# Attention and a routed expert layer in one kernel: one block with shared buffers, earlier normalised rows, and an f32 second expert product

## The chip, the cores and the metric

The kernel runs on one core of one Trainium2 chip. The metric is the device time of one execution in microseconds (us). The profile is one execution of the program, recorded by the hardware profiler; its times are microseconds from the start of the span unless ns is written.

## The reference

Two layers over 2048 tokens (32 sequences of 64) of 128 numbers each, all in float32: cross attention with 16 heads, and a mixture of 8 experts of which every token takes two.

```python
def xattn(q, k, v, ...):                       # q = layernorm(x), k = v = ctx
    qh, kh, vh = heads(q @ Wq.T + bq), heads(k @ Wk.T + bk), heads(v @ Wv.T + bv)
    probs = softmax(einsum('bhqd,bhkd->bhqk', qh, kh) / sqrt(8))
    return concat(einsum('bhqk,bhkd->bhqd', probs, vh)) @ Wo.T + bo

def ffn(hidden_states, ...):                   # hidden_states = layernorm(x)
    logits = flat @ router_w.T + router_b
    topk_vals, topk_idx = top_k(logits, 2)
    topk_w = softmax(topk_vals)
    for e in range(8):
        cw = sum(where(topk_idx == e, topk_w, 0.0))
        y = gelu(flat @ w1[e].T + b1[e], approximate=False)     # 128 -> 512
        y = y @ w2[e].T + b2[e]                                 # 512 -> 128
        out = out + y * cw[:, None]
    return layernorm(out + hidden_states, ln_w, ln_b)

x = x + xattn(layernorm(x), ctx, ctx, ...)
x = x + ffn(layernorm(x), ...)
```

## The kernel before, in words

There are two blocks, each with one instruction stream per engine. `attention` runs first, `experts` second; between them every engine waits at a barrier (L89, the end of the first block's buffers).

**Attention** is a software pipeline over 16 pairs of sequences (128 tokens each), written out in 22 steps (`steps`, L228). Step v works on pair v, v-1, ... v-6 at once: in step v TensorE (PE) transposes the normalised rows xh of pair v (L660), makes the scores of pair v (L629 to L631 and L608), the weighted values of pair v-3 (L688), and the output projection of pair v-4 (L719). GpSimd (POOL) normalises: `normalise(v)` (L303) makes xr (L305) and xh (L312) at the start of its step v, so that PE's transpose of step v waits for POOL's step v. Behind it in the same step POOL makes the second layer norm's 1/sigma (L348 to L352), the residual (L316), the low part of an expert weight (`low_part`, L319, L324), and the scatters (`scatter`, L328, L336), of which the table `SCATTERS` (L47) says the step. A scatter is two indirect DMAs that write a pair's 128 rows to their slots in DRAM, one for each chosen expert. Steps 10 to 21 hold one pair's scatters, steps 12 and 16 two pairs'.

VectorE (DVE) and PE count the slots: `largest_two` and `choose` on DVE, `slots_before` on PE (L633), `place` on DVE (L413), in batches of pairs by the table `BATCHES` (L43). Pairs 14 and 15 (`LAST_BATCH`) are counted, placed and scattered in the second block (L956 to L969, L925 to L928).

All 16 expert weight rows (first and second layer of 8 experts, `w_raw`) are loaded in f32 by SyncE (SP), and each is split in an f16 high part by ScalarE (ACT, L580) and an f16 low part by POOL (L324).

**Experts**: when the slots are known DVE works out a table of the first row and the expert of each of 39 tiles of 128 slots (L972 to L1003); SP reads a tile's first row from it (L897) and loads the tile (L898). Again a pipeline in steps, in which PE does in step v: transpose tile v-2 (L1181), first layer of tile v-3 as 4 times 3 f16 products (L1194 to L1196: high by high, high by low, low by high), second layer of tile v-5 as 4 times 3 f16 products (L1209 to L1211). ACT does bias and Gelu of tile v-3 (L1139); DVE splits the transposed tile (L1029, L1031), adds the expert's bias to the residual rows (L1035), splits h in high and low (L1043, L1045), and makes y (L1054), which POOL scatters (L932). Steps 0 to 8 and 39 to 43 are written out; steps 9 to 38 are five turns of a loop of six steps. DVE's x1 + ln_b, four instructions, stands in steps 2 to 5 (L1021).

**The end** loads y back, mixes each token's two rows, normalises and stores (from L900, L1089 and L1144 on).

Of the kernel before, what the change touches and what calls it, by code (L numbers as in the profile page):

```python
# [5 lines left out]
ALU = mybir.AluOpType  # L6
# [6 lines left out]
P = 128  # L13
D = 128
# [15 lines left out]
for width in (D, D, EXPERTS, EXPERTS * EXPERTS, EXPERTS * PAIRS, P, EXPERTS * D, SLOT_TILES, EXPERTS):  # L30
# [12 lines left out]
BATCHES = {8: (0, 1, 2), 10: (3, 4), 12: (5, 6), 14: (7, 8), 15: (9,), 16: (10,), 17: (11,), 18: (12,), 19: (13,)}  # L43
LAST_BATCH = (14, 15)
# [3 lines left out]
            20: (12,), 21: (13,)}  # L48
SLOT_AT = 408
SCALE = float(HD) ** -0.5  # L50
# [34 lines left out]
def attention(nc, x1, xrow, logits, top, top_i, route, consts16, w_hi, w_lo, row_sb, col_sb, b1_sb, x, ctxT, w4, consts, bo, w_ffn,  # L85
              rows, cols, b1, slot_rows, rows_out):

    with ExitStack() as stack:  # L89
# [6 lines left out]
        def sem(name):  # L96
            return stack.enter_context(nc.semaphore(name))

# [27 lines left out]
        chosen, both, placed, pos = route  # L126
# [19 lines left out]
        pT = [sb(f"pT{i}", [P, 4, 256]) for i in range(SLOTS)]  # L146
# [78 lines left out]

        block = stack.enter_context(nc.Block())
# [10 lines left out]
        def _(sp):  # L237
# [36 lines left out]
            sp.wait_ge(bias_in, 16)  # L274

        @block.gpsimd
        def _(pool):
# [61 lines left out]
            def step(v, v0, steady=False):  # L339
                if runs(v0, 0, steady):  # L340
                    normalise(v, v0 % SLOTS, v0 >= SLOTS)
                    if 1 <= v0 < 1 + PAIRS // CHUNK - 1:
                        rstd_of(v0 - 1 + 1)
# [13 lines left out]
                if runs(v0, 4, steady):  # L357
                    low_part(v - 4)
# [9 lines left out]
            rstd_of(0)  # L368
            steps(pool, step)

        @block.vector
        def _(dve):
# [52 lines left out]
            def step(v, v0, steady=False):  # L425
# [34 lines left out]
                if runs(v0, 0, steady):  # L460
# [39 lines left out]
                if v - 1 in BATCHES:  # L500
                    place(BATCH_NO[v - 1], BATCHES[v - 1])
                if 6 <= v < PAIRS + 5:
                    largest_two(v - 6)
# [4 lines left out]
            steps(dve, step)  # L508

        @block.scalar  # L510
        def _(act):
# [32 lines left out]
            def step(v, v0, steady=False):  # L544
# [4 lines left out]
                if runs(v0, 3, steady):  # L549
                    act.wait_ge(t_ps, v - 2)  # L550
                    a.activation(pT[s3][:].rearrange("p g q -> p (g q)"), psT[:].rearrange("p a q -> p (a q)"),  # L551
# [24 lines left out]
                if runs(v0, 3, steady):  # L576
# [8 lines left out]
            steps(act, step)  # L585

        @block.tensor
        def _(pe):
# [44 lines left out]
            def slots_before(v):  # L633
# [8 lines left out]
                if v == PAIRS + 2:  # L642
                    pe.wait_ge(att_ready, PAIRS)
                count_before(t_, psV[:, SLOT_AT:SLOT_AT + len(pairs) * EXPERTS], both[b % 2], before16, ones16, len(pairs)
                             ).then_inc(slot_ps, 1)

            def step(v, v0, steady=False):
# [72 lines left out]
                if runs(v0, 6, steady):  # L720
# [6 lines left out]
                    if v == PAIRS + 5:  # L727
                        pe.wait_ge(placed_ready, len(BATCHES))
# [4 lines left out]
            steps(pe, step)  # L733

def experts(nc, x1, xrow, logits, top, top_i, route, consts16, w_hi, w_lo, row_sb, col_sb, b1_sb, slot_rows, rows_out, y_rows, out):
# [6 lines left out]
    with ExitStack() as stack:  # L743
        def sb(name, shape, dt=F32):
            return stack.enter_context(nc.sbuf_tensor(name, shape, dt))

        def pb(name, shape, dt=F32):
            return stack.enter_context(nc.psum_tensor(name, shape, dt))

        def sem(name):  # L750
            return stack.enter_context(nc.semaphore(name))

        E, U, C = EXPERTS, mybir.dt.uint32, 2 * PAIRS
        ln_w, ln_b, _, upto_e, limits, count, b2_all, count128, _ = (
            row_sb[:, a:b] for a, b in zip(ROW_AT[:-1], ROW_AT[1:]))
        id32 = col_sb[:, 0:P]
        empty_row = col_sb[:, 2 * P + E:2 * P + E + SLOT_TILES]
        chosen, both, placed, pos = route
        last_no = len(BATCHES)
        half = sb("f_half", [P, PAIRS])  # L760
        gap = sb("gap", [P, PAIRS])
        table_load = sb("table_load", [P, 1])
        ratio = sb("ratio", [P, PAIRS])
        denom = sb("denom", [P, PAIRS])
        wt = sb("wt", [P, 2, PAIRS])
        fills = sb("fills", [P, E, PAIRS])
        tiles = sb("tiles", [P, E])
        tiles_upto = sb("tiles_upto", [P, E, E])
        ends = sb("ends", [P, E])
        before16, ones16 = consts16[:, 0, :], consts16[:, 1, :]  # L770
        room = sb("room", [P, E])
        skipped = sb("skipped", [P, SLOT_TILES, E])
        skips = sb("skips", [P, SLOT_TILES])
        first_row = sb("first_row", [P, SLOT_TILES], mybir.dt.int32)
        passed = sb("passed", [P, SLOT_TILES, E])
        e_f = sb("e_f", [P, SLOT_TILES])
        e_min = sb("e_min", [P, SLOT_TILES])
        codes = [sb(f"codes{i}", [P, SLOT_TILES]) for i in range(2)]
        e_code = sb("e_code", [P, CODES], mybir.dt.int32)
        dst = [sb(f"dst{i}", [P, 1], U) for i in range(GROUP)]  # L780
        xg_row = [sb(f"xg_row{i}", [P, ROW]) for i in range(GROUP)]
        xg = [t[:, 0:D] for t in xg_row]
        xg_hi = [sb(f"xg_hi{i}", [P, P], F16) for i in range(3)]
        xg_lo = [sb(f"xg_lo{i}", [P, P], F16) for i in range(3)]
# [63 lines left out]
        def steps(engine, step, end):  # L848

            for v in range(FIRST):  # L850
                step(v, v, 0)
# [434 lines left out]
```

## Time and profile before

| | us |
|---|---|
| median of 3 runs (312.85 to 313.02) | 312.91 |
| the profiled execution | 311.32 |
| its span | 309.3 |
| PE, DVE, ACT, POOL busy | 234.3, 223.1, 151.4, 143.2 |
| mean granted TensorE clock, share of full | 0.837 |

The span is what the trace covers; the execution's own time holds some 2 us around it. A product on PE is in flight longer than it keeps the next one waiting, so its mean duration is no price: the distance between the starts of neighbouring products is. "Issue" is time in which an engine waited for nothing that the profile shows.

### The profile page before, as it was taken

The page shows a single profiled execution, that of the slowest core. Times are in us where ns is not written, and L with a number is a line of the kernel's source. Part 1 is how long each engine was busy: PE and PEld are TensorE (multiplying, and loading weights), DVE is VectorE, ACT ScalarE, POOL GpSimd, SP SyncE. Part 2 cuts the span into 40 slices and gives each one's busy share as a digit, 9 for nine tenths or more (in the row PEclk, how much of TensorE's full clock was granted, in tenths as well). Part 3 has the DMA queues.
Part 4 walks back from the last instruction along what each step waited for, and adds up shares of the span by engine and source line. Part 5 has one row for each costly group of instructions (what it writes and reads, how often), then busy time and mean ns, then how long its engine had stood idle before and what let it go on. Part 6 is the DMA issues. An engine that isn't in the chain of part 4 may idle for free. (4 is left out here: it accounts for less than half of the span.)

```text
span 309.3 us, 7731 instructions
## 1 busy us (share of the span) xinstructions
PE 234.3 (76%) x2112; PEld 174.7 (56%) x2113; DVE 223.1 (72%) x891; ACT 151.4 (49%) x441; POOL 143.2 (46%) x233
## 2 busy tenths in 40 slices
PE   4778999999885998988319478989899897975000
PEld 1656678787774786745213365658686675754000
DVE  4367987979986678674526388887969797974296
ACT  1355677788774675543202143444444353441283
POOL 7265245545778466765634013233324233334063
PEclk9567998799997797887756779997979999999555
DMA  5838865541223000100011101111211111100624
GB/s 139 248 114 323 319 252 200 187 181 46 71 62 97 19 18 19 35 18 19 17 34 34 45 10 53 54 53 34 63 40 51 51 51 47 55 28 34 210 77 129
DMA packets 21035, 27.37 MB, mean 88 GB/s; under 512 B 2848, under 2 KB 16416, under 8 KB 19984
## 3 DMA queue, kind: packets, MB, share of 16 engines
q1 hardware_dynamic: 18448, 22.23, 22.3%
q0 software_dynamic: 2272, 4.67, 4.5%
q10 hardware_dynamic: 288, 0.14, 0.3%
q8 instruction: 13, 0.21, 0.3%
q14 instruction: 14, 0.11, 0.1%
HBM read 12.40 MB, written 14.63 MB: 87 GB/s over the span
## 5 line engine op out<-in xcount | busy, mean ns | idle before, releaser
L1139 ACT ACTIVATE h<-psH,b_now 128x128 f32<-128x128 f32 x156 | 44.6, 369 | 63.1 <-PE psH L1196 63.1
L932 POOL DMA_INDIRECT y_rows<-y,dst x39 | 37.4, 958 | 80.7 <-DVE y L1054 78.2
L1209 PE MATMUL psY<-w_hi,h_hi 128*128 x156 | 36.7, 236 | 3.4 <-issue 1.4
L1194 PE MATMUL psH<-xg_hi,w_hi 128*128 128x128 f16 x156 | 37.3, 239 | 1.3 <-issue 0.6
L1195 PE MATMUL psH<-xg_lo,w_hi 128*128 128x128 f16 x156 | 36.2, 232 | 0.0
L1196 PE MATMUL psH<-xg_hi,w_lo 128*128 128x128 f16 x156 | 36.2, 232 | 0.0
L688 PE MATMUL psV<-vbd,pT 128*128 128x34 f32 x256 | 33.1, 275 | 3.0 <-DVE att L445 1.8
L1211 PE MATMUL psY<-w_hi,h_lo 128*128 x156 | 35.3, 227 | 0.0
L432 DVE TENSOR_REDUCE nmax<-psS 128x8 f16<-128x512 f32 x32 | 21.8, 681 | 18.7 <-PE psS L608 18.5
L1210 PE MATMUL psY<-w_lo,h_hi 128*128 x156 | 35.1, 226 | 0.0
L688 PEld LDWEIGHTS psV<-vbd,pT 128*128 128x128 f32 x256 | 31.4, 194 | 5.5 <-issue 3.0
L336 POOL DMA_INDIRECT slot_rows<-xrow,pos x28 | 28.5, 1018 | 7.4 <-issue 7.4
L1045 DVE TENSOR_TENSOR h_lo<-h,h_hi 128x512 f16<-128x512 f32 x39 | 27.0, 692 | 1.3
L1043 DVE CAST h_hi<-h 128x512 f16<-128x512 f32 x39 | 17.6, 451 | 14.2 <-ACT h L1139 13.6
L551 ACT ACTIVATE pT<-psT 128x1024 f32<-128x1024 f32 x16 | 16.4, 1024 | 16.4 <-PE psT L669 16.4
L1194 PEld LDWEIGHTS psH<-xg_hi,w_hi 128*128 x156 | 15.7, 101 | 13.6 <-issue 7.4
L1181 PE MATMUL psX<-col_sb,xg_row 128*128 128x128 f32 x39 | 12.9, 331 | 13.2 <-issue 6.1
L458 DVE TENSOR_SCALAR qbd<-q_stack,cst 128x512 f16<-128x512 f16 x64 | 20.6, 384 | 2.2 <-ACT q_stack L565 1.9
L1209 PEld LDWEIGHTS psY<-w_hi,h_hi 128*128 128x128 f16 x156 | 15.6, 100 | 11.5 <-issue 8.8
L348 POOL TENSOR_SCALAR nmean<-mv 128x1 f32<-128x1 f32 x16 | 3.2, 198 | 40.5 <-DVE mv L491 40.5
L324 POOL TENSOR_TENSOR w_lo<-w_raw,w_hi 128x512 f16<-128x512 f32 x16 | 18.5, 1156 | 0.0
L1195 PEld LDWEIGHTS psH<-xg_lo,w_hi 128*128 x156 | 16.4, 105 | 0.2
(175 smaller groups left out, 640.0 us busy)
## 6 DMA issues: line engine op xcount, KB each, us to landing
slot_rows<-blank SPq DMA_DIRECT2D x8, 1032.0 KB, 5.6
w_raw<-w_ffn SPq DMA_DIRECT2D x16, 256.0 KB, 3.2
xg_row<-slot_rows SPq DMA_DIRECT2D x39, 64.5 KB, 1.8
y_back<-y_rows SPq DMA_DIRECT2D x4, 512.0 KB, 5.5
x_sb<-x_rows SPq DMA_DIRECT2D x4, 256.0 KB, 3.5
ctx<-ctxT SPq DMA_DIRECT2D x16, 64.0 KB, 2.6
row_sb<-rows SPq DMA_DIRECT2D x1, 827.5 KB, 5.0
out<-x SPq DMA_DIRECT2D x3, 256.0 KB, 2.3
```

The source lines that it names most:

```text
L336: g.indirect_dma_start(slot_rows, bass.IndirectOffsetOnAxis(pos[:, t, i:i + 1], 0), xrow[:, t, i, :], None).then_inc(rows_out, 16)
L432: v_.tensor_reduce(nmax[(v0 - lag) % SLOTS][:, 2 * h:2 * h + 2, 0:4], psS[:, :, 0:256].rearrange("p g (h k) -> p g h k", h=4), AX.X, ALU.m ...
L688: last = t_.matmul(psV[:, P + 34 * hp:P + 34 * hp + 34], pT[s3][:, hp // 2, P * (hp % 2):P * (hp % 2) + P], vbd[s3][:, :, hp, :], start=Tr ...
L932: g.indirect_dma_start(y_rows, bass.IndirectOffsetOnAxis(dst[u % GROUP][:], 0), y[u % 3][:], None).then_inc(y_out[u % 3], 16)
L1045: v_.tensor_tensor(h_lo[r][:], h[r][:], h_hi[r][:], ALU.subtract).then_inc(h_ready, 1)
L1139: last = a.activation(h[r][:, P * c:P * c + P], psH[r][:, P * c:P * c + P], ACT.Gelu, bias=b1_now[r][:, c:c + 1])
L1194: t_.matmul(psH[r][:, f], w1_hi, xg_hi[r][:], start=True, stop=False)
L1195: t_.matmul(psH[r][:, f], w1_hi, xg_lo[r][:], start=False, stop=False)
L1196: last = t_.matmul(psH[r][:, f], w1_lo, xg_hi[r][:], start=False, stop=True)
L1209: t_.matmul(psY[r][:, 0:D], h_hi[r][:, f], w2_hi, start=c == 0, stop=False)
L1210: t_.matmul(psY[r][:, 0:D], h_hi[r][:, f], w2_lo, start=False, stop=False)
L1211: last = t_.matmul(psY[r][:, 0:D], h_lo[r][:, f], w2_hi, start=False, stop=c == FC - 1)
```

## The change

It does these things:

1. The two blocks are one. `experts` no longer opens a block: it takes the attention's buffers (its PSUM tiles are psA, psS, psT, psRq, psRk; y_back lies on the raw first-layer weights, weighted on x_sb, mixed on x_res, normed on blank, scaled on pT) and returns five functions that each engine's stream calls at its end.
2. Pairs 14 and 15 have batches of their own (steps 20 and 21) and are scattered behind step 21. The per-expert totals are counted by PE beside batch 15. PE then runs 16 filler products where it ran 20.
3. SP reads the first rows of the first six tiles before it waits for the last scatter; x1 + ln_b stands on DVE ahead of the tiles.
4. POOL makes xh of pair v+1 in step v (pair 0 ahead of the steps).
5. The second layer of a tile is 4 f32 products (h by the raw f32 weights), so w_hi and w_lo hold 8 weight rows in place of 16, eight casts on ACT and eight subtractions on POOL are gone, and the splits of h on DVE (L1043, L1045) are gone. ACT's Gelu waits for y_ps of the tile that used its buffer last.

```diff
-BATCHES = {8: (0, 1, 2), ..., 19: (13,)}
-LAST_BATCH = (14, 15)
+BATCHES = {8: (0, 1, 2), ..., 19: (13,), 20: (14,), 21: (15,)}
-            20: (12,), 21: (13,)}
+            20: (12,), 21: (13,), 22: (14, 15)}
@@ POOL, attention
             def step(v, v0, steady=False):
-                if runs(v0, 0, steady):
-                    normalise(v, v0 % SLOTS, v0 >= SLOTS)
+                if v + 1 < PAIRS:
+                    normalise(v + 1, (v + 1) % SLOTS, v + 1 >= SLOTS)
...
-                if runs(v0, 4, steady):
+                if 0 <= v - 4 < EXPERTS:
                     low_part(v - 4)
...
             rstd_of(0)
+            normalise(0, 0, False)
             steps(pool, step)
+            for t in SCATTERS[PAIRS + LAST_STAGE]:
+                scatter(t)
+            pool_experts(pool)
@@ DVE, attention
+                if v >= PAIRS + 4:
+                    place(BATCH_NO[v - 1], BATCHES[v - 1])
                 if 3 <= v0:
                     dve.wait_ge(pv_ps, v - 2)
...
             steps(dve, step)
+            place(BATCH_NO[PAIRS + 5], BATCHES[PAIRS + 5])
+            vector_experts(dve)
@@ ACT, attention
-                if runs(v0, 3, steady):
+                if 0 <= v - 3 < EXPERTS:
                     act.wait_ge(wraw_in, 16 * v - 32)
@@ PE, attention
+                if v == PAIRS + 5:
+                    t_.matmul(psV[:, TOTAL_AT:TOTAL_AT + EXPERTS], ones16, both[b % 2][:, 0, :], start=True, stop=False)
+                    t_.matmul(psV[:, TOTAL_AT:TOTAL_AT + EXPERTS], ones16, both[b % 2][:, 1, :], start=False, stop=True)
...
             steps(pe, step)
+            slots_before(PAIRS + 5)
+            for _ in range(GAP_FILL):
+                t_.matmul(psS[:, 0, :], warm[:, 0:P], warm[:], start=True, stop=True)
+            tensor_experts(pe)
@@ SP, experts
             sp.wait_ge(rows_known, 1)
+            ahead = [first_of(t) for t in range(GROUP)]
             sp.wait_ge(rows_out, 16 * 2 * PAIRS)
@@ DVE, experts
+        for k in range(BLOCKS):
+            v_.tensor_tensor(x1[:, quad(k), :], x1[:, quad(k), :], ln_b..., ALU.add).then_inc(x1b_ready, 1)
...
-                    dve.wait_ge(gelu_ready, v - 2)
-                    v_.tensor_copy(h_hi[r][:], h[r][:]).then_inc(hhi_ready, 1)
-                    dve.wait_ge(hhi_ready, v - 2)
-                    v_.tensor_tensor(h_lo[r][:], h[r][:], h_hi[r][:], ALU.subtract).then_inc(h_ready, 1)
@@ PE, experts
-                    pe.wait_ge(h_ready, v - (OUT_LAG - 1))
+                pe.wait_ge(gelu_ready, v - (OUT_LAG - 1))
...
-                        t_.matmul(psY[r][:, 0:D], h_hi[r][:, f], w2_hi, start=c == 0, stop=False)
-                        t_.matmul(psY[r][:, 0:D], h_hi[r][:, f], w2_lo, start=False, stop=False)
-                        last = t_.matmul(psY[r][:, 0:D], h_lo[r][:, f], w2_hi, start=False, stop=c == FC - 1)
+                    last = t_.matmul(psY[r][:, 0:D], h[r][:, f], w2[:, bass.ds(expert, 1), f].rearrange("p a f -> p (a f)"),
+                                     start=c == 0, stop=c == FC - 1)
```

The line numbers of the changed kernel differ by a few from those of the kernel before. How the instructions now stand, at three places:

```order
L1196 REGISTER_ALU
L1196 MATMUL psH<-xg_hi,w_lo 128x128
L1209 ISA
L1209 MATMUL psY<-w_hi,h_hi 128x128
L1210 REGISTER_ALU
L1210 MATMUL psY<-w_lo,h_hi 128x128
L1211 MATMUL psY<-w_hi,h_lo 128x128
L1209 ISA
L1209 MATMUL psY<-w_hi,h_hi 128x128
L1210 REGISTER_ALU
L1210 MATMUL psY<-w_lo,h_hi 128x128
L1211 MATMUL psY<-w_hi,h_lo 128x128
```

And now:

```order
L1191 REGISTER_ALU
L1191 MATMUL psS<-xg_hi,w_lo 128x128
L1202 ISA
L1202 MATMUL psRq<-w_raw,h 128x128
L1202 ISA
L1202 MATMUL psRq<-w_raw,h 128x128
```

Three products and two sequencer instructions became one product and one sequencer instruction, four times a tile.

POOL, in the attention, from the four scatters of step 12 (pairs 2 and 3) to the next pair's xh and the second norm's three instructions. Before:

```order
L316 TENSOR_TENSOR x_res<-x_sb,bvo 128x128
L324 TENSOR_TENSOR w_lo<-w_raw,w_hi 128x512
L336 DMA slot_rows<-xrow,pos 17280x129 x4
L305 TENSOR_TENSOR xr<-x_sb,rstd 128x128
L312 TENSOR_TENSOR xh<-xr,nmr 128x128
L348 TENSOR_SCALAR nmean_2<-mv_2 128x1
```

And now:

```order
L350 TENSOR_TENSOR x_res<-x_sb,bvo 128x128
L370 DMA slot_rows<-xrow,pos 17280x129 x4
L339 TENSOR_TENSOR xr<-x_sb,rstd 128x128
L346 TENSOR_TENSOR xh<-xr,nmr 128x128
L382 TENSOR_SCALAR nmean_2<-mv_2 128x1
```

The rows look alike, but the xh behind the four scatters was pair 13's before and is pair 14's now; pair 13's stands a step earlier, and the subtraction for w_lo is gone from this step on.

SP, at the start of the experts, where the tiles' first rows are read (TENSOR_LOAD) and the first tiles loaded. Now:

```order
L921 TENSOR_LOAD first_row
L921 ISA x2
L929 ISA
L929 DMA xg_row<-slot_rows 128x129
L929 ISA
L929 DMA xg_row<-slot_rows 128x129
L929 ISA
L929 DMA xg_row<-slot_rows 128x129
```

Six such reads now stand in a row, of which the first line above is the last, and the first six loads follow without a read between them; before, each load had its read right ahead of it.

## Rows read from the trace of the kernel before

**Rows 1.** The page, its first line.

```profile
span 309.3 us, 7731 instructions
```

**Rows 2.** Busy time by window; us, each engine's busy us, granted clock, DMA share, GB/s.

```profile
172.70:191.20 18.50, 13.47 (x128) 10.96 (x128) 14.56 (x44) 7.37 (x30) 2.86 (x3) 0.82 0.15 38
191.20:272.30 81.10, 73.12 (x751) 54.69 (x751) 67.19 (x211) 37.21 (x150) 28.78 (x30) 0.96 0.17 49
```

**Rows 3.** The chain of waits in the tiles' loop; start us, us, what.

```profile
204.67 0.06 PE psH L1195
...
206.64 1.14 issue
...
247.03 0.23 PE psY L1209
248.12 0.17 PE psX L1181
248.30 0.23 PE psH L1194
249.42 0.23 PE psY L1209
```

**Rows 4.** Instructions in order of time, PE, attention; start us, us, engine line op.

```profile
82.69 0.39 PE L630 MATMUL psA<-ctx,w 128*128 128x128 f32 x2
82.91 0.39 PE L631 MATMUL psA<-w,ctx 128*128 128x128 f32 x2
83.24 0.40 PE L682 MATMUL psRq<-id,nmax 128*32 128x128 f16 x4
...
101.57 0.63 PE L630 MATMUL psA<-ctx,w 128*128 128x128 f32 x2
102.00 0.64 PE L631 MATMUL psA<-w,ctx 128*128 128x128 f32 x2
```

**Rows 5.** Groups of instructions by line, DVE; busy us, mean ns, idle before.

```profile
L1045 DVE TENSOR_TENSOR h_lo<-h,h_hi 128x512 f16<-128x512 f32 x39 | 27.0, 692 | 1.3
L1043 DVE CAST h_hi<-h 128x512 f16<-128x512 f32 x39 | 17.6, 451 | 14.2 <-ACT h L1139 13.6
```

**Rows 6.** Instructions in order of time, steps 11 to 14 of the attention.

```profile
80.69 0.30 PE L660 MATMUL psA<-cst,xh 128*128 128x128 f32 x1 [0.76 <-POOL xh L312]
...
97.39 0.40 POOL L312 TENSOR_TENSOR xh<-xr,nmr 128x128 f32<-128x128 f32 x1
...
97.93 0.45 PE L660 MATMUL psA<-cst,xh 128*128 128x128 f32 x1 [3.19 <-POOL xh L312]
...
103.38 0.69 DVE L432 TENSOR_REDUCE nmax<-psS 128x8 f16<-128x512 f32 x1 [5.10 <-PE psS L608]
...
106.53 0.47 PE L660 MATMUL psA<-cst,xh 128*128 128x128 f32 x1
```

**Rows 7.** Instructions in order of time, from the attention's end to the first tile.

```profile
155.82 0.17 DVE L481 TENSOR_TENSOR logits<-psV,row_sb 128x8 f32<-128x8 f32 x1 [0.47 <-PE psV L729]
157.18 0.96 POOL L336 DMA_INDIRECT slot_rows<-xrow,pos  x1 [0.30 <-issue]
161.14 0.17 DVE L957 MAX8 top<-logits 128x8 f32<-128x8 f32 x1 [5.15 <-PEq L89]
162.69 0.28 DVE L972 TENSOR_TENSOR fills<-psX,row_sb 128x128 f32<-128x128 f32 x1
165.46 0.20 DVE L991 SCALAR_TENSOR_TENSOR first_row<-skips,row_sb 128x39 int32<-128x39 f32 x1
172.72 0.33 PE L1181 MATMUL psX<-col_sb,xg_row 128*128 128x128 f32 x1 [3.29 <-DMA xg_row<-slot_rows]
```

**Rows 8.** The chain of waits over the same stretch.

```profile
167.36 2.46 DMA slot_rows<-xrow,pos
169.89 0.47 SPq L897
170.89 0.35 SPq L898
```

More of the change, by code:

```diff
@@ L82, in slot_numbers, with xattn_moe_kernel @@
         return nc.vector.tensor_reduce(pos[:, pairs[0]:pairs[-1] + 1, :], placed[:, 0:len(pairs)], AX.X, ALU.add)
[L85 to L86 removed]
+def xattn_moe_kernel(nc, x, ctxT, w4, consts, bo, w_ffn, rows, cols, b1, out):
     with ExitStack() as stack:
@@ new lines, in sb, with sem @@
+    def sb(name, shape, dt=F32):
+        return stack.enter_context(nc.sbuf_tensor(name, shape, dt))
+    def sem(name):
+        return stack.enter_context(nc.semaphore(name))
+    E, U, C = EXPERTS, mybir.dt.uint32, 2 * PAIRS
+    ln_w, ln_b, _, upto_e, limits, count, b2_all, count128, _ = (
+        row_sb[:, a:b] for a, b in zip(ROW_AT[:-1], ROW_AT[1:]))
+    id32 = col_sb[:, 0:P]
+    empty_row = col_sb[:, 2 * P + E:2 * P + E + SLOT_TILES]
+    half = sb("f_half", [P, PAIRS])
+    gap = sb("gap", [P, PAIRS])
@@ new lines, in experts @@
+    h = [sb(f"h{i}", [P, FC * P]) for i in range(3)]
+    y = [sb(f"y{i}", [P, D]) for i in range(3)]
+    oraw = sb("oraw", [P, PAIRS, 6])
+    omv = sb("omv", [P, PAIRS, 2])
+    oveps = sb("oveps", [P, PAIRS])
+    orstd = sb("orstd", [P, PAIRS])
+    onmean = sb("onmean", [P, PAIRS])
+    onmr = sb("onmr", [P, PAIRS])
+    half_set = sem("half_set")
+    table = sem("table")
+    gap_ready = sem("gap_ready")
+    ratio_ready = sem("ratio_ready")
+    rows_known = sem("rows_known")
+    tab_ready = sem("tab_ready")
@@ new lines, in steps, with runs, first_coded @@
+    def steps(engine, step, end):
+        for v in range(FIRST):
+            step(v, v, 0)
+        with engine.Fori(0, (LAST - FIRST) // GROUP) as i:
+            for k in range(GROUP):
+                step(i * GROUP + (FIRST + k), FIRST + k, i)
+        for v in range(LAST, end):
+            step(v, v, 0)
+    def runs(v0, lag):
+        return FIRST <= v0 < FIRST + GROUP or 0 <= v0 - lag < SLOT_TILES
+    def first_coded(v0):
+        first = v0 - (v0 - FIRST) % GROUP - OUT_LAG
+        return first if FIRST <= v0 < LAST else min(max(first, 0), CODES - 1)
@@ new lines, in tensor, with step @@
+    def tensor(pe):
+        t_ = nc.tensor
+        pe.wait_ge(tab_ready, 1)
+        pe.wait_ge(w2_in, 16 * PAIRS)
+        code = [0]
+        def step(v, v0, i):
+            if asks(v0):
+                code[0] = coded(t_, v, v0)
+            if runs(v0, 2):
+                r = (v0 - 2) % 3
+                r = (v0 - 2) % GROUP
+                pe.wait_ge(xg_in[r], (i + (v0 - 2) // GROUP) * 16 + 16)
+                if v0 > 2:
+                    pe.wait_ge(xg_ready, v - 2)
+                t_.transpose(psX[:, 0:P], xg[r], id32).then_inc(xg_ps, 1)
+            if runs(v0, 3):
@@ L1242 @@
+        steps(pe, step, SLOT_TILES + OUT_LAG)
+    return sync, gpsimd, vector, scalar, tensor
 def kernel(**inputs):
```

763 lines of the change are left out of this document (333 added, 430 removed).

## The prediction

> **What bounds the kernel now.** I read the busy time by window first, to cut the span of 309.3 us [rows 1] into the attention (to 156), the passage to the experts (to 172.7), the tiles (to 281.9) and the end (27.4, which the change leaves as it is). Then I read the chain of waits in each part, and the instructions in order of time where it turns.
>
> The tiles: seven steps take 18.5 us, five turns of the six-step loop 81.1, so 16.22 a turn; PE is busy 73.1 of the 81.1 and DVE 67.2 [rows 2]. PE's own step is read where nothing holds it: 247.03 to 248.12 is a second layer (1.09), 0.18 the transpose, 248.30 to 249.42 a first layer (1.12), in all 2.39 [rows 3]. Six are 14.3, and at the loop's edge PE stands for 1.14 [rows 3]: 15.5. The other 0.7 of a turn is PE and DVE waiting for each other in turn, since DVE has 1.14 of splitting h in each tile [rows 5].
>
> The attention: most steps take about 7 us, with PE and DVE both nearly full. The exception is where POOL's scatters stand ahead of xh. Step 11 waits 0.76 for xh, step 12 about as much, and step 13 waits 3.19, from before 95 to 97.93, behind four scatters [rows 6]. After that wait the products run at half distance per time (0.43 in place of 0.22 for an f32 product [rows 4]), that is, at 1.2 GHz in place of 2.4 GHz: the granted clock fell after PE had stood still. DVE therefore waits 5.10 us [rows 6].
>
> The passage: the last logits are there at 155.99, the last scatter of the first block is issued at 158.14, and the second block's first instruction starts at 161.14, after a barrier. Pair 14's and 15's scatters come last, the last landing 2.46 after its start at 167.36; SP reads a first row and issues the load at 170.89, and the first transpose starts at 172.72 [rows 7, 8].
>
> **The change part by part**, against the profiled execution's 311.32 us, which lies 1.6 under the median of 312.91; I put the difference on the median.
>
> *xh one pair ahead.* The waits of steps 11 and 12 are each at most 0.8, but DVE is without a gap there, so of those 1.6 I count 0.6. In step 13 the transpose can start when the values are copied, at about 94.8: 3.1 earlier, and with the clock full the scores come 2.2 earlier still, so DVE's 5.10 goes. What is late next is DVE itself, with some 6.9 of work a step: the step from 88.2 to 97.9 took 9.7, the next 8.6. I take 5.5 for all of the attention. Bounds: 2.5 (the clock falls elsewhere, DVE or POOL holds) and 8 (steps 14 and 15 also shrink to 7). POOL's queue holds in every step what it held, with the normalising of pair v+1 in place of v; in step 12 it has some 7.4 of work, of which nothing but the next xh is urgent, and that is now a step ahead. In step 3 xh no longer waits behind the blank buffers' memset, but qbd on DVE is ready no earlier than 24.9 there: nothing counted. The eight casts on ACT lie beside waits of ACT for PE, the eight subtractions on POOL beside its waits for DVE: nothing counted for either.
>
> *The passage.* PE now counts pair 14 ahead of the transpose of pair 15, and so pair 15's logits come some 1.2 later, at 157.2. Two largest and choosing 0.9, PE's counting 0.35, placing 0.6, the gap 0.2: the table starts at 159.3 and has the first rows 2.97 later (162.69 to 165.66 [rows 7]), at 162.3. Then six reads by SP in a row. A read lies between 0.47 (its first part) and 0.82 (169.89 until the load's own set-up; the load is issued at 170.89 [rows 8]); I take 0.65, nearest to what lies between two loads less the issue: 3.9, so 166.2. From the first issue to the first transpose it was 1.83 [rows 7, 8]: 168.0. The other branch, POOL's: 158.14 plus four scatters of 1.26, the last starting at 162.2 and landed 2.46 later, at 164.7; it no longer decides. The barrier's 3.0 is gone, the added wait of PE for placing in steps 20 and 21 lies ahead of DVE's wait for PE and costs under 0.3. So 172.72 becomes 168.0: **4.7 less**, with bounds 3.6 (reads of 0.82) and 6.1 (reads hidden behind the scatters). DVE's four x1 + ln_b (0.68 each) fit in before 168.
>
> *The second layer in f32.* A tile loses 12 f16 products that keep PE 1.09 and gains 4 f32 ones. The trace has f32 products of the same shape back to back at full clock: 82.69 to 82.91 is 0.22, 82.91 to the next line 0.33 [rows 4]. So a layer is 3 times 0.22 and a last 0.28: 0.94. The bounds are 0.88 and 1.2 (each as the dearer distance, should the address by register or the wide weight load not hide). The step is 2.24, a turn 6 times 2.24 and the edge's 1.14: 14.6, where it took 16.22, because DVE's split is gone and with it the 0.7. Five turns: 8.1 less. Against that: at 1.2 GHz an f32 product takes 0.43 (101.57 to 102.00 [rows 4]), while a step of before lost almost nothing to the clock in the loop, which was granted 0.96 of full [rows 2] and took the same time with and without. I leave one such stretch of 3.4 us in the loop, worth 1.2. So the loop gives **6.9**. The five second layers behind it give 0.15 each, 0.8. The first seven steps, 18.5 us with stalls on h's split and x1 + ln_b, become seven steps of 2.24, 15.7: 2.8. The next bound is PE still; DVE has 1.3 a tile left, ACT 1.4, SP's read and load 1.2, and a tile's load, issued when y of six tiles before is made, has two steps (4.5) for 2.9. Gelu's new wait is for a layer that PE finished two steps before.
>
> The rule of the Trainium skill that speaks against this, from FP8 and Floating Point Precision, TensorE Precision Notes, is that true FP32 takes four passes through the array; three f16 products take three. By it the layer would grow by a third of its array time. The rows show that the array is not what the f16 products wait for, as 12 of them at 0.06 would be 0.7 and take 1.09.
>
> **The sum**: 5.5 + 4.7 + 6.9 + 0.8 + 2.8 = 20.7. The profiled execution would come to 290.6, the median to **292.2**.
>
> **Rivals.** *The f32 products don't hide their loads or addresses*: a layer of 1.15. Against it: the run of 0.22; for it: their addresses here come from a register. The loop keeps only the 0.7 a turn, less clock, 2.5; the first steps 1.5; in all 14.2, so 298.7. *The attention keeps its length*, since the clock falls in another place and DVE is full: for it, the clock also falls in steps without a stall; 0.5 in place of 5.5, so 297.2. That would also be how it looks if xh were not really a pair ahead, held by a wait of POOL; its only one, for the transpose two pairs before, passes early. *Four passes against three*: if PE's sequencer is not what spaces the f16 products, three cost 0.06 each, 0.18, against 0.22 to 0.24 [rows 3, 4], and a layer grows by 0.2, 39 times: 8 more, less 3.5 for DVE's share and 2.8 at the start; so the tiles come out 1.7 longer, and with attention and passage the gain is 8.5: 304.4. This is the skill's rule named above as a mechanism of this kernel, and the trace speaks against it. *Slower*: PE's clock stays at 1.2 GHz through the tiles, as it did at the passage. A step is then 0.3 for the transpose, 4 times 0.32 (three f16 at 0.107) and 4 times 0.43: 3.3, or 135 us for 39 with edges, against 109.2, so 26 more, less 10.2: 328.7. It decides from some 19 tiles of the 39 at the low clock; for it, an f32 product doubles in length where the old layer did not; against it, PE has more to do in each step than before and the loop had 0.96.
>
> **How the numbers follow.** The forecast has 0.66, loads that don't hide 0.14, an attention of the old length 0.11, four passes 0.05, the low clock 0.04. The bounds of the three terms together run from 284 (8 in the attention, 6.1 in the passage, 15 in the tiles) to 303 (2.5, 3.6 and 4); the two milder rivals together would give 303.7, just outside. A measurement of this kernel tells 0.2%, some 0.6 us, from no change. Faster by more: 0.95; within: 0.01; slower: 0.04, the low clock.
>
> **What would show it.** PE's transpose of pair 13 should follow its filler within 0.5 us, with no wait for xh from step 2 on; the first tile's transpose should come about 11 us behind the last logits, where it came 16.7 behind them [rows 7], without a barrier; the second layer should take 0.88 to 1.0 from its first product to the next transpose, a loop turn 14.4 to 14.8, with DVE under 60% busy in it. A turn over 15.5 or a layer over 1.1 would make the prediction wrong at its largest term; a first load of SP before 165 or after 168, at its second.

## The result, and the profile after

The changed kernel ran at 283.12 us (median of 4 runs, 281.58 to 289.67), the kernel before at 312.88: a ratio of 0.904, with a 95% interval from 0.900 to 0.908. A second measurement of the same kernel gave 283.79 us and 0.908, from 0.902 to 0.914. The forecast was 292.2 with a range from 284 to 303: the sign was right, and the size was 9 us short, 0.9 below the low end of the range.

Some executions of most kernels here are a few per cent longer than the rest; the ratios leave them out, the rows below are from the second profile of the changed kernel (282.52 us) because the first fell on such an execution (289.67 us), and where only a longer one of a variant was profiled, only distances inside its trace are read. The second profile's page begins:

```profile
span 280.7 us, 7168 instructions
```

Busy time by window, in the columns of [rows 2] (PE, PE's weight loads, DVE, ACT, POOL, then granted clock, DMA share and GB/s). The windows are the first seven tile steps, the five turns of the loop, and steps 11 and 12 of the attention:

```profile
164.00:176.80 12.80, 11.65 (x111) 10.28 (x112) 7.08 (x30) 7.36 (x30) 2.88 (x3) 0.87 0.19 48
176.80:244.30 67.50, 62.27 (x631) 53.66 (x631) 36.03 (x151) 37.22 (x150) 28.72 (x30) 1.00 0.21 59
80.20:88.30 8.10, 7.19 (x69) 5.93 (x70) 7.53 (x33) 5.03 (x12) 5.99 (x10) 0.86 0.21 65
88.30:96.70 8.40, 8.40 (x68) 6.76 (x67) 6.17 (x30) 5.14 (x12) 6.04 (x10) 0.70 0.27 73
```

The two first windows answer to [rows 2]: 18.5 us became 12.8, and 81.1 became 67.5. PE is now busy 92% of the loop and DVE 53%.

Instructions in order of time on PE, one step in the middle of a loop turn (start us, us, what):

```profile
195.38 0.27 PE L1176 MATMUL psA<-col_sb,xg_row 128*128 128x128 f32 x1
195.49 0.22 PE L1189 MATMUL psT<-xg_hi,w_hi 128*128 128x128 f16 x1
...
195.66 0.22 PE L1189 MATMUL psT<-xg_hi,w_hi 128*128 128x128 f16 x1
...
196.11 0.22 PE L1191 MATMUL psT<-xg_hi,w_lo 128*128 128x128 f16 x1
196.32 1.15 PE L1202 MATMUL psT<-w_raw,h 128*128 x8
197.31 0.27 PE L1176 MATMUL psA<-col_sb,xg_row 128*128 128x128 f32 x1
```

A step is 1.93. The distances between starts are what counts: the transpose takes 0.11, then twelve f16 products stand 0.056 apart (195.49 to 196.11 and one more: 0.67), there is a gap of 0.15, and the f32 layer takes 0.99 (196.32 to 197.31).

The same view of the kernel before, over the step of [rows 3] (first product of a second layer, transpose, first product of a first layer, and of the next second layer):

```profile
247.03 0.23 PE L1209 MATMUL psY<-w_hi,h_hi 128*128 x1
...
247.97 0.32 PE L1181 MATMUL psX<-col_sb,xg_row 128*128 128x128 f32 x1
248.30 0.23 PE L1194 MATMUL psH<-xg_hi,w_hi 128*128 128x128 f16 x1
...
249.42 0.23 PE L1209 MATMUL psY<-w_hi,h_hi 128*128 x1
```

From start to start the second layer took 0.94, the transpose 0.33 and the first layer 1.12. The chain in [rows 3] has 248.12 for the transpose, because a piece of the chain begins where the one before it ended. So the step went from 2.39 to 1.93, and none of that came from the second layer: 0.94 became 0.99. The transpose went from 0.33 to 0.11, and the first layer with its gap from 1.12 to 0.82, and the edit changes neither.

The same view at the loop's edge, the last step of one turn and the first of the next:

```profile
201.13 0.27 PE L1176 MATMUL psA<-col_sb,xg_row 128*128 128x128 f32 x1
...
204.03 0.32 PE L1176 MATMUL psA<-col_sb,xg_row 128*128 128x128 f32 x1 [0.62 <-issue]
...
206.63 0.27 PE L1176 MATMUL psA<-col_sb,xg_row 128*128 128x128 f32 x1
```

The turn from 190.51 to 204.03 has steps of 2.64, 2.23, 1.93, 1.90, 1.92 and 2.90. So the edge of a turn reaches over three steps, and costs 2.1 beyond six times 1.9. Before, the same sum leaves 1.9 (16.22 less six times 2.39).

Instructions in order of time in the attention, on PE (L708 transposes xh and starts steps 11, 12, 13 and 15; L674 and L675 are f32 products):

```profile
80.15 0.33 PE L708 MATMUL psA<-cst,xh 128*128 128x128 f32 x1
83.40 0.40 PE L730 MATMUL psRq<-id,nmax 128*32 128x128 f16 x4 [0.61 <-DVE nmax L470]
84.32 1.05 PE L736 MATMUL psV<-vbd,pT_all 128*128 128x34 f32 x8 [0.30 <-DVE att L483]
88.33 0.42 PE L708 MATMUL psA<-cst,xh 128*128 128x128 f32 x1
91.94 0.63 PE L674 MATMUL psA<-ctx,w 128*128 128x128 f32 x2
92.37 0.63 PE L675 MATMUL psA<-w,ctx 128*128 128x128 f32 x2
96.22 0.58 PE L703 MATMUL psT<-warm 128*128 128x512 bf16 x1
96.68 0.47 PE L708 MATMUL psA<-cst,xh 128*128 128x128 f32 x1
111.20 0.33 PE L708 MATMUL psA<-cst,xh 128*128 128x128 f32 x1
```

Pair 13's transpose at 96.68 waits for nothing, where it waited 3.19 [rows 6]. Pair 15's stands at 111.20; before, it stood at 114.26. But f32 products stand 0.43 apart in step 12, and that step was granted 0.70 of the clock (the fourth window above). The fall began in step 11, which was granted 0.86. Ahead of it PE had waited 0.61 and 0.30, about as long as in step 11 of before (0.76 for xh [rows 6]), and not 3.19. So the low clock was there without the long stall.

The passage, in order of time (the logits of pairs 14 and 15, the end of the table, the last scatter, the first tile), and its chain of waits:

```profile
150.21 0.17 DVE L521 TENSOR_TENSOR logits<-psV,row_sb 128x8 f32<-128x8 f32 x1 [0.95 <-PE psV L776]
152.97 0.17 DVE L521 TENSOR_TENSOR logits<-psV,row_sb 128x8 f32<-128x8 f32 x1 [0.96 <-PE psV L776]
157.67 0.20 DVE L1002 SCALAR_TENSOR_TENSOR first_row<-skips,row_sb 128x39 int32<-128x39 f32 x1
157.87 0.96 POOL L370 DMA_INDIRECT slot_rows<-xrow,pos  x1 [0.30 <-issue]
164.00 0.33 PE L1176 MATMUL psA<-col_sb,xg_row 128*128 128x128 f32 x1 [4.42 <-DMA xg_row<-slot_rows]
```

```profile
157.90 0.49 SPq L921
...
161.75 0.15 SPq L921
162.15 1.81 DMA xg_row<-slot_rows
```

From the last logits' end to the first tile's transpose it is 10.86 (153.14 to 164.00), where it was 16.73 [rows 7]; the first profile of the changed kernel has 10.85. The six reads take 157.90 to about 162.0, some 0.69 each, and the first load goes behind them.

Set against the terms, span against span:

| | forecast | measured |
|---|---|---|
| last logits earlier (155.99 to 153.14) | 4.3 | 2.9 |
| logits to the first tile's transpose | 5.9 | 5.9 |
| first seven tile steps | 2.8 | 5.7 |
| five turns of the loop | 6.9 | 13.6 |
| behind the loop | 0.8 | 0.6 |
| sum | 20.7 | 28.6 |

(The forecast's 5.5 for the attention and 4.7 for the passage are split here at the last logits, which it put 5.5 less 1.2 earlier.)

### The profile page after: what moved, and what is told of

Same layout as the page of the kernel before. It is cut to its first block, busy times and chain, and to the rows that moved or that the text cites. A ratio compares the mean times of both kernels' runs of the same rounds, so it can differ in the third digit from the quotient of the medians.

```text
span 287.9 us, 7153 instructions
## 1 busy us (share of the span) xinstructions
PE 226.1 (79%) x1937; PEld 182.2 (63%) x1953; DVE 180.5 (63%) x819; ACT 147.1 (51%) x433; POOL 133.5 (46%) x225
## 4 chain that ended last, share of the span: by engine, by line
PE 58%; DVE 20%; issue 7%; ACT 6%; DMA 5%; SPq 1%; POOL 1%; DVEq 0%; ACTq 0%; POOLq 0%
PE psV L736 7%; PE psRq L1202 5%; PE psRk L1202 4%; PE psT L1202 4%; PE psT L717 3%; DVE qbd L496 3%; PE psS L1189 3%; PE psA L1176 2%; PE psS L1191 2%; PE psS L1190 2%; PE psRq L663 2%; DVE nmax L470 2%; PE psV L767 2%; PE psA L673 2%; DMA xg_row<-slot_rows 2%
## 5 line engine op out<-in xcount | busy, mean ns | idle before, releaser
L1145 ACT ACTIVATE h<-psS,b_now 128x128 f32<-128x128 f32 x104 | 29.7, 368 | 30.8 <-PE psS L1191 27.1
L736 PE MATMUL psV<-vbd,pT_all 128*128 128x34 f32 x256 | 35.6, 288 | 2.8 <-ACT pT_all L593 1.7
L736 PEld LDWEIGHTS psV<-vbd,pT_all 128*128 128x128 f32 x256 | 33.8, 207 | 5.3 <-ACT pT_all L593 2.2
L593 ACT ACTIVATE pT_all<-psT 128x1024 f32<-128x1024 f32 x16 | 16.4, 1023 | 20.6 <-PE psT L717 20.6
L1189 PE MATMUL psS<-xg_hi,w_hi 128*128 128x128 f16 x104 | 21.3, 229 | 0.2
L1190 PE MATMUL psS<-xg_lo,w_hi 128*128 128x128 f16 x104 | 21.1, 227 | 0.0
L1191 PE MATMUL psS<-xg_hi,w_lo 128*128 128x128 f16 x104 | 21.1, 227 | 0.0
L1202 PE MATMUL psRk<-w_raw,h 128*128 x104 | 14.9, 287 | 1.6 <-issue 1.6
L1202 PE MATMUL psRq<-w_raw,h 128*128 x104 | 14.9, 287 | 1.4 <-issue 1.4
L1202 PE MATMUL psT<-w_raw,h 128*128 x104 | 14.9, 287 | 0.0
L1202 PEld LDWEIGHTS psRk<-w_raw,h 128*128 128x128 f32 x104 | 12.6, 191 | 3.4 <-issue 2.8
L717 PE MATMUL psT<-qbd,k_stack 128*64 128x256 f16 x128 | 13.5, 350 | 1.3 <-DVE qbd L496 1.2
L1202 PEld LDWEIGHTS psRq<-w_raw,h 128*128 128x128 f32 x104 | 12.6, 191 | 3.0 <-issue 2.4
```

The lines of the kernel that those rows point to most:

```text
L717: last = t_.matmul(psT[c, g // 2, 256 * (g % 2):256 * (g % 2) + 256], k_stack[s3][:, g, c], qbd[s3][:, g, :, c], start=True, stop=True)
L736: last = t_.matmul(psV[:, P + 34 * hp:P + 34 * hp + 34], pT[s3][:, hp // 2, P * (hp % 2):P * (hp % 2) + P], vbd[s3][:, :, hp, :], start=Tr ...
L1145: last = a.activation(h[r][:, P * c:P * c + P], psH[r][:, P * c:P * c + P], ACT.Gelu, bias=b1_now[r][:, c:c + 1])
L1189: t_.matmul(psH[r][:, f], w1_hi, xg_hi[r][:], start=True, stop=False)
L1190: t_.matmul(psH[r][:, f], w1_hi, xg_lo[r][:], start=False, stop=False)
L1191: last = t_.matmul(psH[r][:, f], w1_lo, xg_hi[r][:], start=False, stop=True)
```

## Experiments

The question was why the first layer, which the change doesn't touch, went from 1.12 to 0.82. The theory: PE's sequencer works out each operand's address from the expert's number, and it was this that spaced the f16 products. Four long f32 products with one address each let it get ahead of the array, and the next first layer then runs at the array's pace. The rivals: it comes from something else in the change, or the weight loads spaced the products.

**The change, run again**, for a profile and for the spread.

> The changed kernel once more, for a profile that can be laid beside that of the kernel before. Both theories: 281 to 284 us. If the earlier rows of xh were worth what was forecast, PE shows no wait for xh from step 2 on and the transpose of pair 15 starts near 109; if the granted clock takes the gain back, it starts near 114, as in the kernel before. Tiles: a turn of the loop 13.5 us, the second layer 0.99 from its first product to the next transpose, the first layer 0.80.

It is the kernel whose rows stand above: 283.79 us.

**The change with the second layer of before** (12 f16 products on split h, 16 split weight rows):

```diff
-    last = t_.matmul(psY[r][:, 0:D], h[r][:, f], w2[:, bass.ds(expert, 1), f]..., start=c == 0, stop=c == FC - 1)
+    t_.matmul(psY[r][:, 0:D], h_hi[r][:, f], w2_hi, start=c == 0, stop=False)
+    t_.matmul(psY[r][:, 0:D], h_hi[r][:, f], w2_lo, start=False, stop=False)
+    last = t_.matmul(psY[r][:, 0:D], h_lo[r][:, f], w2_hi, start=False, stop=c == FC - 1)
```

> The changed kernel with the second layer put back to 12 f16 products (and the splits of h and of all 16 weight rows). Theory A, PE's sequencer spaces the f16 products and gets ahead only while an f32 layer runs: the first layer is back at 1.12 us, a turn at 16.2, and the kernel at 299 to 301 us. Theory B, the first layer became faster through the one block and the shared PSUM tiles: the first layer stays at 0.80, the turn is 14.5 to 15, and the kernel takes 289 to 292.

Measured: 306.76 us (304.97 to 309.1), a ratio to before of 0.984, from 0.975 to 0.992. PE in order of time, one step in the middle of a turn (L1184 the transpose, L1197 and L1199 the first and third product of each part of the first layer, L1212 the second layer):

```profile
207.90 0.33 PE L1184 MATMUL psA<-col_sb,xg_row 128*128 128x128 f32 x1
208.22 0.23 PE L1197 MATMUL psS<-xg_hi,w_hi 128*128 128x128 f16 x1
208.34 0.22 PE L1199 MATMUL psS<-xg_hi,w_lo 128*128 128x128 f16 x1
208.46 0.23 PE L1197 MATMUL psS<-xg_hi,w_hi 128*128 128x128 f16 x1
...
209.34 0.23 PE L1212 MATMUL psRq<-w_hi,qbd 128*128 x1
...
210.29 0.32 PE L1184 MATMUL psA<-col_sb,xg_row 128*128 128x128 f32 x1
```

The transpose is back at 0.32, three products of the first layer take 0.24 or more in place of 0.17, the first layer and its gap are 1.12 (208.22 to 209.34), the second layer is 0.95 (209.34 to 210.29), a turn is 16.2. All other parts of the change are in this kernel, so the faster first layer came with the f32 second layer (and what goes with it, the missing splits) and not from the joined blocks. The kernel was some 6 longer than the 299 to 301 expected: its last logits end at 155.71, where those of before did at 155.99, so almost nothing of the attention's gain was left there.

**The kernel before with the f32 second layer alone:**

```diff
-    t_.matmul(psY[r][:, 0:D], h_hi[r][:, f], w2_hi, start=c == 0, stop=False)
-    t_.matmul(psY[r][:, 0:D], h_hi[r][:, f], w2_lo, start=False, stop=False)
-    last = t_.matmul(psY[r][:, 0:D], h_lo[r][:, f], w2_hi, start=False, stop=c == FC - 1)
+    last = t_.matmul(psY[r][:, 0:D], h[r][:, f], w_raw[:, bass.ds(expert + EXPERTS, 1), f]..., start=c == 0, stop=c == FC - 1)
```

> The kernel before with nothing but the second layer in f32 (raw weights kept, no splits of h, 8 weight rows in f16). Theory A: first layer 0.80 us, turn 13.5, kernel 295 to 297 us. Theory B: first layer 1.12, turn 14.6 or more, kernel 301 to 303.

Measured: 289.16 us (286.14 to 296.15), ratio 0.918, from 0.911 to 0.925; a turn of the loop is 13.45 (five turns from 192.20 to 259.44), as in the change. By the ratio this part alone is worth some 26 us, where the whole change is worth 30. The expectation had 295 to 297, some 6 to 8 too long. In the trace the stretch from the first tile's transpose to the end is 115.6 (178.66 to 294.3), where it was 136.6 before (172.72 to 309.3). That is 21 of the 26; where the other 5 came from is taken up below.

**The kernel before with xh one pair ahead alone** (`normalise(v + 1, ...)` in step v, and pair 0's ahead of the steps).

> The kernel before with nothing but xh one pair ahead. Theory A, POOL's xh holds PE in steps 11 to 13 and its wait lets the clock fall: 306 to 309 us, no wait for xh after step 2. Theory B, the clock falls elsewhere and DVE is full: 311 to 313 us, though the waits for xh are gone.

Measured: 311.75 us (309.32 to 316.54), ratio 0.993, from 0.989 to 0.998. That is 2.1 us, between 0.7 and 3.5, where the forecast had 5.5 for all of the attention. In its trace PE waits for xh once, for 0.2 in all, and the clock still fell: 100.00 to 104.00 was granted 0.50. So the waits went and most of the expected gain didn't come, which is the second of the two theories put on record for this run.

**The kernel before with fixed addresses** in both layers. Every tile then takes the weights of expert 0, so this kernel leaves out the choice of the expert:

```diff
-    w1_hi = w_hi[:, bass.ds(expert * 2, 1), f].rearrange("p a f -> p (a f)")
-    w1_lo = w_lo[:, bass.ds(expert * 2, 1), f].rearrange("p a f -> p (a f)")
+    w1_hi = w_hi[:, 0, f]
+    w1_lo = w_lo[:, 0, f]
...
+    w2_hi = w_hi[:, 1, f]
+    w2_lo = w_lo[:, 1, f]
```

> The kernel before with the weights of both layers at fixed addresses (expert 0 for every tile, so the output is another one); all instructions and sizes stay but the address arithmetic for the weights. Theory A, PE's sequencer spaces the f16 products with its ISA and REGISTER_ALU steps: both f16 layers fall from 1.1 us to 0.67 to 0.8, and the turn falls from 16.2 to what DVE's 2.2 us of work a tile and the loop's edge allow, 14 to 15 us. Theory C, an f16 product with 128 weights and 128 columns is spaced by its weight load: layers stay at 1.1 and the turn at 16.2.

Measured: 300.84 us (299.51 and 302.18), ratio 0.959, from 0.951 to 0.966. PE in order of time, one step, and the loop's window over 14 steps:

```profile
211.28 0.33 PE L1181 MATMUL psX<-col_sb,xg_row 128*128 128x128 f32 x1 [0.49 <-DVE xg_lo L1031]
211.45 0.22 PE L1194 MATMUL psH<-xg_hi,w_hi 128*128 128x128 f16 x1
211.56 0.22 PE L1196 MATMUL psH<-xg_hi,w_lo 128*128 128x128 f16 x1
...
212.12 0.22 PE L1209 MATMUL psY<-w_hi,h_hi 128*128 128x128 f16 x1
...
212.73 0.22 PE L1211 MATMUL psY<-w_hi,h_lo 128*128 128x128 f16 x1
213.53 0.32 PE L1181 MATMUL psX<-col_sb,xg_row 128*128 128x128 f32 x1 [0.58 <-DVE xg_lo L1031]
```

```profile
206.57:237.18 30.61, 21.68 (x326) 19.29 (x327) 27.72 (x90) 16.16 (x65) 12.64 (x14) 1.00 0.20 56
```

The first layer takes 0.67 (211.45 to 212.12) with the same weight loads as before and with DVE's splits still there, and the second layer's last product starts 0.61 behind its first, which makes 0.67 too. So neither the loads nor the splits spaced the products; the work for the addresses did. PE then waits for DVE, busy 91% of the window, the splits included: 14 steps take 30.6, 2.19 each. A turn of six steps is thus 13.1, less than the 14 to 15 expected. With its splits as they stand the old scheme gets no further than this, and it is worth only 12.6 us.

**The change with a fixed address in the f32 layer** (`w2[:, 0, f]` in place of `w2[:, bass.ds(expert, 1), f]`). It too leaves out the choice of the expert, in the second layer.

> The changed kernel with the second layer's f32 weights at a fixed address (expert 0's, so the output is another one). Theory A: the f32 products already cover their address step, so the second layer stays at 0.95 to 1.0 us and the first at 0.80 or up to 0.1 less; turn 12.9 to 13.5. Rival: the f32 products wait for their address; the layer falls to 0.88 and the turn by 0.6 or more.

Measured: two runs, 272.21 and 281.47 us, too far apart for a ratio; the profile is of the first. PE in order of time, one step, and the loop's window:

```profile
191.28 0.27 PE L1176 MATMUL psA<-col_sb,xg_row 128*128 128x128 f32 x1
191.39 0.22 PE L1189 MATMUL psT<-xg_hi,w_hi 128*128 128x128 f16 x1
...
192.07 1.13 PE L1202 MATMUL psT<-w_raw,h 128*128 128x128 f32 x8
193.04 0.27 PE L1176 MATMUL psA<-col_sb,xg_row 128*128 128x128 f32 x1
```

```profile
174.54:234.59 60.05, 59.16 (x632) 53.14 (x631) 36.20 (x150) 37.03 (x151) 28.55 (x31) 1.00 0.23 67
```

The f32 layer itself hardly changes (0.97, in place of 0.99): its products cover their own addresses. What goes is the gap of 0.15 ahead of it and part of the loop's edge, so a turn is 12.0, where 12.9 to 13.5 was expected. The sequencer is thus still on the path of the changed kernel, in the gap and at the edge.

**The change with two, and with no, first rows read ahead** of the wait for the last scatter (`range(GROUP)` becomes `range(2)`, or `range(0)`).

> The changed kernel with two first rows read ahead of the wait for the last scatter where it read six. If the six reads of 0.69 us are what the first tile waits for, its load is issued some 1.6 us earlier relative to the last logits, since two reads are done at 159.3 and the scatters landed at about 160.3: 1.2 to 1.8 us off the kernel. Rival: the later loads then come too late (1.16 apart) and PE waits for tile 2 or 3; the kernel stays within 0.5 us of the change.

> The change with each first row read right before its load, and the reads behind the wait for the last scatter, as in the kernel before. In the change the six reads take from 157.9 to 162.0 and the last scatter lands at about 160.3, so the first load could go at 160.3 plus one read of 0.69, at 161.0 in place of 162.15. Theory X (the six reads decide when the tiles start): the first tile's transpose 0.8 to 1.2 earlier, 10.0 behind the last logits, and then loads 1.2 apart for the first tiles, which a step of 2 to 2.5 hides: kernel 281.5 to 283. Theory Y (DVE's four x1 + ln_b, which end at 162.28, or the scatter decide it): 10.9 behind the last logits as now, kernel 283 to 284.

With two: 283.67 us (282.17 to 289.85), ratio 0.903, from 0.897 to 0.908. With none: 284.53 us (281.77 to 295.18), ratio 0.908, from 0.900 to 0.916. Neither can be told from the change by its time, though two reads were expected to give 1.2 to 1.8. Only the passage in the traces shows a gain. With two reads ahead (last logits, last scatter, first load, first tile):

```profile
158.80 0.17 DVE L521 TENSOR_TENSOR logits<-psV,row_sb 128x8 f32<-128x8 f32 x1 [0.95 <-PE psV L776]
163.69 0.95 POOL L370 DMA_INDIRECT slot_rows<-xrow,pos  x1 [0.30 <-issue]
168.06 0.33 PE L1176 MATMUL psA<-col_sb,xg_row 128*128 128x128 f32 x1 [1.99 <-DMA xg_row<-slot_rows]
```

Last logits to first transpose: 9.09 with two (158.97 to 168.06), 9.84 with none (165.74 to 175.58), 10.86 with six. So the six reads in a row were on the path, and two of them hide behind the scatter. The scatter decides then: 163.69, 2.37 in flight, and the load goes at 166.22.

**The change with xh made in its own step**, as before.

> The changed kernel with xh made in its own step again. If the earlier xh is worth in the change what it was worth alone on the kernel before (1.2 us of 313), the kernel takes 284 to 285.5. If it is worth the 4 us by which the attention ended earlier in the changed kernel, 287 to 288, with waits for xh of 0.8, 0.8 and 3 us in steps 11 to 13.

Measured: 291.38 us, six runs from 282.68 to 293.35, too far apart for a ratio. The shortest equals the change, five of the six lie over 288. Its trace has the waits for xh back, 1.08, 1.13 and 2.34 in steps 11 to 13; what they cost in time this run doesn't show.

**The change with PE's tile steps written out straight**, and, in a second kernel, with those of PE, DVE and ACT:

```diff
-    def steps(engine, step, end):
+    def steps(engine, step, end, plain=False):
+        if plain:
+            for v in range(end):
+                step(v, v, 0)
+            return
...
-        steps(pe, step, SLOT_TILES + OUT_LAG)
+        steps(pe, step, SLOT_TILES + OUT_LAG, plain=True)
```

> The change with PE's stream of tile steps written out straight, 44 steps in place of 9, five turns of a loop of six, and 5; the other engines keep their loops, and the codes of six tiles are still read in every sixth step. In the change's trace four of the six steps of a turn take 1.90 to 1.98 from one first-layer transpose to the next, while the last takes 2.5 to 2.95, the first 2.6 and the second 2.2: 2 us a turn beyond six times 1.9. Theory P (the branch back of PE's own loop stands in the last step's 0.8 to 0.9): the last step falls to about 2.1, a turn to 12.7, the kernel to 279 to 280. Theory Q (reading the code and working out six expert numbers from it is the cost, and stands at the same place): a turn stays at 13.5 and the kernel at 282 to 284. Theory R (straight code has to be fetched as it runs, a loop's lies ready): steps over 1.9 everywhere, the kernel above 285.

> The change with the tile steps of PE, VectorE and ScalarE all written out straight; POOL and SP as in the change. If the edge of a turn is PE's own branch alone, this is as with PE's stream alone written out, within 1 us. If the branches of DVE and ACT are on the path (PE waits for their results at the edge), 1 to 3 us less than that. If fetching straight code costs, more in each of them and above 285.

PE's alone: 283.0 us (279.25 to 288.27), ratio 0.900, from 0.886 to 0.915. All three: 281.69 (279.9 to 287.45), ratio 0.899, from 0.890 to 0.907. PE's alone, the steps that were the turn's last and first:

```profile
202.26 0.27 PE L1180 MATMUL psA<-col_sb,xg_row 128*128 128x128 f32 x1
...
204.45 0.30 PE L1180 MATMUL psA<-col_sb,xg_row 128*128 128x128 f32 x1
...
206.95 0.27 PE L1180 MATMUL psA<-col_sb,xg_row 128*128 128x128 f32 x1
```

The last step falls to 2.19, the next stays at 2.50. Six steps take 12.97 (178.27 to 243.10 for thirty), 0.5 less than with the loop. So what the branch back costs is a third of the edge at most. The rest may be the reading of the code and of the expert numbers from it, which still stands there; no run took that out. The steps between grew by up to 0.1. With all three engines straight six steps take 13.05 (178.02 to 243.29 for thirty), so the branches of DVE and ACT were not on the path. In time both are at the limit of what these runs resolve.

**Both together**: two reads ahead, PE's steps straight.

> The two edits that each took something out of the change's trace, in one kernel: two first rows read ahead of the wait for the last scatter in place of six, and PE's tile steps written out straight. With two reads ahead the first tile's transpose came 9.1 behind the last logits' end in place of 10.9; with PE written out straight a turn of six steps took 12.97 in place of 13.50, 2.6 over five turns. If the two add up: 283.1 less 1.8 less 2.6 = 278.7, so 278 to 280, and the passage 9.1 and the turn 13.0 in the trace. If the first tiles now wait for loads instead (the reads that are no longer ahead stand between them, 1.2 apart), the first steps give the 1.8 back: 280 to 281.5.

Measured: 279.54 us (277.74 to 286.83), ratio 0.894, from 0.890 to 0.899. The expectation had 278 to 280. The passage is 9.0 (152.95 to 161.95), six steps take 13.25 (not the 12.97 of PE's straight steps alone). This is the fastest of the kernels that compute everything, some 3.5 us under the change. Its trace is 3.1 shorter (277.6 against 280.7), 1.9 of it in the passage and 1.3 in the five turns: the two edits add up.

## Why the prediction fell short

*What bounds the kernel.* The cut into parts and the bound of each were right: PE in the tiles and the scatter, table and reads in the passage. Two readings were wrong. The smaller one is the old second layer, put at 1.09 where it took 0.94 from start to start. The larger one is why PE needed 1.12 for a first layer. The prediction itself used the reason for the second layer ("the array is not what the f16 products wait for, as 12 of them at 0.06 would be 0.7 and take 1.09"), and didn't ask what else was spaced by it.

*The second layer* was forecast at 0.94 and takes 0.99, inside its bounds. (Four products at the dearer distance of 0.33 would be 1.3, not the upper bound of 1.2; nothing hangs on it.) But the 0.15 a layer that this was to save isn't there. The 1.09 and the transpose's 0.18 were read off the chain, where the transpose's piece begins at 248.12, while it started at 247.97. On PE the f32 layer is 0.05 dearer than the f16 one (0.94; 1.05 two steps on). That the step got shorter all the same is the next point.

*The failed step* is the sum of a step, "2.24", in which the transpose (0.18, by its start 0.33) and the first layer (1.12) were left as they stood. They take 0.11 and 0.82 with its gap, and these two are all of the step's gain. The middle three steps of the turn from 190.51 take 5.75 where 6.72 was forecast; its three edge steps take 7.77 where 7.86 was (three steps and 1.14). So a turn is 13.52 and not 14.58, 5.3 over five turns. The runs showed the cause: with the f16 second layer put back the first layer is 1.12 again, and with fixed addresses it is 0.67 with no f32 layer. The 0.7 a turn that DVE's split was thought to cost can't be seen to have gone: beyond six equal steps a turn cost 1.9 before and 2.1 now.

*The low-clock stretch in the loop*, for which 1.2 was taken off, didn't come: the loop was granted 1.00.

*The first seven steps* were mis-sized by a count. "Seven steps of 2.24" has seven second layers, but the first three steps have none. They take 1.14, 1.52 and 1.41, 4.07 where 6.72 was counted. The other four take 8.73 where 8.96 was.

*The attention* was forecast at 5.5. Pair 14's logits end 4.35 earlier (154.73 to 150.38). What PE's counting gives back before pair 15's is 1.5, where 1.2 was forecast (the two logits are 2.76 apart, and were 1.26). The wait for xh went as predicted, but the clock's fall didn't go with it, which was the condition of the second rival; that one took 0.5 for the attention, too little. And the attention's end isn't firm: 153.14, 151.45, 154.95, 154.52 and 152.95 in five profiles of kernels with the same instructions up to there, and from 158.97 to 165.74 in three more. How its gain divides among xh, the eight weight rows no longer split and the clock stays open. With xh ahead alone it is 2.1 us in time. Two things speak for the eight rows, for which the forecast counted nothing: with xh ahead and 16 rows split the last logits came at 155.71, and the kernel before with the f32 layer gained some 5 beyond its tiles (26 less 21, by its ratio's interval 2 to 7). Its edits ahead of the tiles are those eight rows, the order in which the weight rows lie, and a wait of SP. Neither is proof.

*The passage* behind the logits was forecast at 10.8 and took 10.86, reads at 0.65 and took 0.69. The mark given for the first load, between 165 and 168, was in the times of before, without the attention's gain; with the 2.85 added, 162.15 is 165.0, at its edge.

*Four passes against three* was the rival with 0.05. The Trainium skill's rule (FP8 and Floating Point Precision, TensorE Precision Notes: true FP32 goes through the array four times) did not decide this kernel, and the two kernels with fixed addresses show where it would: there a second layer is 0.67 in f16 and 0.97 in f32. The rival's time of 304.4 isn't borne out, since with its addresses the f16 layer cost 0.94. Even so the f16 scheme loses, since DVE's splits then set its pace, 2.19 a step.

*The range* let the tiles give 15 at most, and they gave 19.9. It was built from the bounds of the terms that the change touches, with none for those it leaves alone.

The Trainium skill says (TensorE: Matmul & The Clock Gate, Architectural detail) that TensorE's queue holds 64 instructions. What the rows show fits with a queue filled behind long products: the f16 products behind an f32 layer stand 0.056 apart, and 0.08 on average behind an f16 one. How deep it is, no run here shows.

## What to carry to other kernels

Take the price of an instruction from the starts of its neighbours, not from the pieces of a chain of waits, which begin where the last one ended. If one kind of product is spaced by its engine's sequencer, so are its neighbours of the same kind: price the whole step, not only the edited layer, and ask what the sequencer does in the time that it gains. Fewer and longer products with register-addressed operands can beat more and shorter ones even where the array has more to do. And when steps are counted, list what each of the first ones holds; work done ahead of a wait is free only up to the moment that the wait would have ended.

## What the runs showed of the hardware

- An address that depends on a register holds PE longer than an f16 product of 128x128x128: a part of three products with two such addresses took 0.24 and more, with fixed ones 0.17, that is 0.056 a product. An f32 product (0.24 to 0.25) covers its one address: 0.99 a layer against 0.97 with a fixed one.
- Twelve f16 products, each with its own weight load, ran 0.056 apart. The Trainium skill gives about 81 ns a product for a stream of loads and products of this width (TensorE: Matmul & The Clock Gate, Back-to-back issue gap). Here the measurement decides: 0.056.
- The granted clock fell in attention steps 11 and 12 (0.86 and 0.70) after waits of PE of 0.61 and 0.30, so the stall of 3.19 of before was not what this fall needed.
- A loop's edge reached over three steps of PE: 0.9, 0.7 and 0.3 over 1.9. With PE's steps written out straight the last step's 2.90 became 2.19.
